# A Mamba-2 layer with a routed expert layer: a reordered preparation, and three expert tiles beside the first chunk

## The chip, the core and the metric

One NeuronCore of a Trainium2 chip. The metric is the time of the program on the device in microseconds (us), the median of several runs. A profiled execution gives the trace; its span runs from the first to the last instruction, and is a little shorter than its time.

## The reference

Input are 2048 tokens of 128 channels. Cut to what matters:

```python
xn = layernorm(x)
# s: a Mamba-2 layer on rmsnorm(xn) * norm_w, with its residual
z, x_ssm, B, C, dt_raw = split(rmsnorm(xn) * norm_w @ in_proj_w.T)    # 256, 256, 128, 128, 4 columns
x_conv = silu(causal_conv4(x_ssm) + conv_b); dt = softplus(dt_raw + dt_bias)
h_t = h_{t-1} * exp(-exp(A_log) * dt_t) + (dt_t * x_conv_t) B_t       # 4 heads, state 64 x 128 each
y_t = h_t C_t + D * x_conv_t
s = xn + (y * silu(z)) @ out_proj_w.T
# g: each token goes to the one of 8 experts with the largest xn @ Wg + bg
g = silu(gelu(xn @ W1[e]) @ W2[e])                                     # 128 -> 512 -> 128
out = x + s * g
```

## The kernel before

The scan is done in 16 chunks of 128 tokens (NT), in matrix form: inside a chunk with a 128 x 128 matrix of decays per head, between chunks with a state. The experts' tokens are sorted into 23 tiles of 128 (NJ): each tile belongs to one expert, its rows are gathered from DRAM by an indirect DMA, and its results are scattered back by another.

Every engine has its own program, and the order of its work is written out by hand; semaphores join them. There are three stages.

**Preparation.** Tokens are normalised (`xq`) and transposed in four groups of 512 (`xqT`, lines 340 to 371). TensorE (PE) then makes, in this order: the 12 small columns of each token (4 for dt, 8 router logits; `small_products`, 32 matmuls with 12 columns each, lines 345 to 349), the gates z (`gates(0)` to `gates(3)`, lines 383 to 403), the tokens' ranks within their expert (lines 398, 399), the sums of log decays (lines 408 to 417), and the keys of the scan (`read_keys`, four groups, line 390). VectorE (DVE) does softplus and the routing from line 989 to 1135, a chain of small operations; the rows of log decays are copied at line 1087 and spread at lines 686, 855 and 1095. ScalarE (ACT) does Silu of the gates (line 664), then eight exponentials `decay_matrices(0..7)` of two chunks each (line 691), each after `log_decays` on PE, which sums into four banks (`QUAD`) and adds the mask `never` as the last summand (lines 421 to 430). Between them lie the first convolutions: PE `conv_inputs` (line 353), ACT `last_tap` (line 670), DVE `conv_taps` (three operations, line 1121), ACT `conv_tanh` (line 726), DVE `conv_out` (line 1211).

**The loop.** `step(n)` handles chunk n: PE `chunk_output` (lines 498, 502), `transpose_inputs` (466), `scores` (474), `chunk_state` (485) and `project_out` (541); DVE `outputs`, `gated`, `inputs`, `decayed_scores` (1149), `next_state` (1197), `with_tokens` (1203). Beside it runs a given number of expert tiles. `TILES` gives it: two in steps 0 to 10, one in step 11, none in steps 12 to 15. A tile on PE is `hidden(j+1)` (line 445, 8 instructions), `back(j)` (line 454, 8 instructions) and `transpose_in(j+2)` (line 435); ACT does Gelu (711) and two copies (707, 718). `X_AT` says beside which step each later convolution is computed, `KEYS_AT` when DVE makes the decayed keys of chunks 11 to 15 (line 1241), `SECOND` which chunk is prepared as a second one in a step. From chunk 11 on (`LATE`) the output comes in another form (`late_output`, lines 506 to 527).

**The end.** When all scatters have landed, the expert results are loaded in four groups (lines 319, 790), ACT does Silu (793), and DVE's `finish(k)` multiplies and adds the input (1253, 1255) for four groups of four chunks, of which the last waits for the last projection. SyncE (SP) stores each group (322).

Of the kernel before, what the change touches and what calls it, by code (L numbers as in the profile page):

```python
# [5 lines left out]
F32 = mybir.dt.float32  # L6
# [6 lines left out]
P = 128  # L13
# [3 lines left out]
NH = 4  # L17
# [43 lines left out]
RANK = NT * NSM  # L61
# [11 lines left out]
KEYS_AT = {3: 11, 6: 12, 8: 13, 9: 14, 10: 15}  # L73

QUAD = (0, 1, 4, 5)

KEY_BANK = (6, 7, 2, 2)
# [9 lines left out]
def mamba_moe(nc, x, w_in, w_out, w1, w2, consts, out):  # L87
    with ExitStack() as ctx:
# [13 lines left out]
        def c(name):  # L102
# [76 lines left out]
        w_bc = x_w[:, 1, 0:D]  # L179
# [3 lines left out]
        state_d = sb("state_d", [P, DI])  # L183
        yo = sb("yo", [P, 2, 2, P])
# [15 lines left out]
        pair_a = ctx.enter_context(nc.psum_tensor("pair_a", [P, 2, 512], F32))  # L200
        single = [ctx.enter_context(nc.psum_tensor(f"bank{i}", [P, 512], F32)) for i in (2, 3)]
        pair_b = ctx.enter_context(nc.psum_tensor("pair_b", [P, 2, 512], F32))
        single += [ctx.enter_context(nc.psum_tensor(f"bank{i}", [P, 512], F32)) for i in (6, 7)]
        pairs = [pair_a, pair_b]
        bank = [pair_a[:, 0, :], pair_a[:, 1, :], single[0][:], single[1][:], pair_b[:, 0, :], pair_b[:, 1, :],
                single[2][:], single[3][:]]
# [12 lines left out]
        xqT_ps, xqT_done, xqT_dve, small_ps = (sem(n) for n in ("xqT_ps", "xqT_done", "xqT_dve", "small_ps"))  # L219
# [22 lines left out]
        out_done = [sem(f"out_done{i}") for i in range(NG)]  # L242
        gate_done, out_stored = sem("gate_done"), sem("out_stored")
        u_done = [sem(f"u_done{i}") for i in range(NG)]
# [33 lines left out]
        def _(sp):  # L278
# [41 lines left out]
            for g in range(NG):  # L320
                sp.wait_ge(out_done[g], 1)
                sp.dma_start(out_tiles[:, group(g), :], xn[:, group(g), :]).then_inc(out_stored, 16)
            sp.wait_ge(out_stored, 16 * NG)

        @block.tensor
        def _(pe):
# [13 lines left out]
            def transpose_group(g, b):  # L340
                for t in range(g * GT, (g + 1) * GT):
                    ins = tr(bank[b][:, t % GT * P:(t % GT + 1) * P], xq[:, t, :], ident[:])
                ins.then_inc(xqT_ps, 1)

            def small_products(g):
                for t in range(g * GT, (g + 1) * GT):
                    ins = mm(bank[2][:, t * NSM:(t + 1) * NSM], tokens_T(t * P, P), w_s[:, WDT:WDT + NSM],
                             start=True, stop=True)
                return ins
# [5 lines left out]

            pe.wait_ge(ident_ready, 2)
            pe.wait_ge(xqa_done, 4)
# [24 lines left out]

            def gates(g):
                for h in range(2):
                    ins = mm(pairs[g % 2][:, h, :], w_s[:, WZ + h * P:WZ + (h + 1) * P], tokens_T(g * GP, GP),  # L385
                             start=True, stop=True)
                ins.then_inc(z_ps, 1)
# [931 lines left out]
```

## Time and profile before

| | before |
|---|---|
| median of 3 runs | 149.15 us (149.12 to 149.26) |
| the profiled execution: time, span | 149.22 us, 147.5 us |
| mean granted clock of PE | 0.983 |
| busy: PE, DVE, ACT, POOL | 133.4, 107.0, 81.4, 68.8 us |
| first `chunk_state` (end of the preparation) | starts at 51.84 us |
| first expert result loads (end of the scatters) | issue at 134.69 us |

PE's clock has two levels, 1.2 and 2.4 GHz; the granted clock of a stretch is the share of 2.4 GHz that it had. All times in the text are from the start of the span.

### The profile page before, as it was taken

What the parts mean: (1) busy time and instruction counts of PE and PEld (TensorE: products, weight loads), DVE (VectorE), ACT (ScalarE), POOL (GpSimd) and SP (SyncE); (2) the same over time, 40 slices, a digit from 0 to 9 for tenths busy, and PEclk for the clock granted to TensorE, in tenths of its full rate; (3) what the DMA queues carried; (4) which work ended last, traced back from release to release, by engine and by line L of the source; (5) the groups of instructions that cost most, each with busy time, mean ns of one, the idle gap of its engine ahead of it and who ended that gap; (6) DMA issues with size and microseconds to landing.
All of it is one profiled execution on the core that took longest, in us unless ns stands there. A gap on an engine that the chain in (4) does not pass through costs nothing.

```text
span 147.5 us, 3173 instructions
## 1 busy us (share of the span) xinstructions
PE 133.4 (90%) x1001; PEld 102.0 (69%) x1003; DVE 107.0 (73%) x315; ACT 81.4 (55%) x198; POOL 68.8 (47%) x101
## 2 busy tenths in 40 slices
PE   6999997978878599989999999999999997999980
PEld 2349743523223488878989898998988987988860
DVE  0788559596822959976867969679879775796692
ACT  3088446877768598553647273646457462670320
POOL 7437995010760305473657474746555633264000
PEclk9999789999999999999999999999999999999997
DMA  4993002678993133434354443343333420001944
GB/s 108 382 431 127 0 0 94 228 202 193 258 308 121 18 76 92 154 78 117 96 184 107 111 125 89 128 108 110 103 118 102 110 37 20 18 22 50 252 142 142
DMA packets 13743, 19.03 MB, mean 129 GB/s; under 512 B 1664, under 2 KB 8384, under 8 KB 13472
## 3 DMA queue, kind: packets, MB, share of 16 engines
q1 hardware_dynamic: 9872, 13.72, 31.5%
q0 software_dynamic: 1744, 4.07, 9.5%
q10 hardware_dynamic: 2112, 1.05, 2.5%
q8 instruction: 8, 0.13, 0.4%
q14 instruction: 7, 0.06, 0.1%
HBM read 15.19 MB, written 3.64 MB: 128 GB/s over the span
## 4 chain that ended last, share of the span: by engine, by line
PE 58%; DVE 21%; ACT 7%; DMA 7%; issue 4%; SPq 0%; DVEq 0%
PE bank L454 13%; PE pair_a L445 11%; PE bank L502 4%; PE pair_a L385 4%; PE bank L353 3%; PE pair_b L485 3%; ACT L L691 3%; DMA xs<-x 3%; PE pair_b L541 3%; DVE cv L1121 3%; PE bank L498 2%; DMA L<-f_rows 2%; PE pair_a L426 2%; PE bank L466 2%; DVE xn L1253 2%
## 5 line engine op out<-in xcount | busy, mean ns | idle before, releaser
L865 POOL DMA_INDIRECT f_rows<-f_t,tok_out x23 | 23.1, 1004 | 35.9 <-ACT f_t L718 35.9
L860 POOL DMA_INDIRECT xg<-xn_rows,tok_in x23 | 23.2, 1007 | 18.0 <-DVE tok_out L1135 6.9
L454 PE MATMUL bank<-w_s,hT 128*128 x184 | 25.5, 282 | 0.0
L445 PEld LDWEIGHTS pair_a<-xgT,w_t 128*128 128x128 f32 x184 | 22.9, 192 | 3.3 <-issue 1.6
L445 PE MATMUL pair_a<-xgT,w_t 128*128 128x128 f32 x184 | 24.7, 278 | 0.0
L454 PEld LDWEIGHTS bank<-w_s,hT 128*128 128x128 f32 x184 | 22.3, 192 | 2.1 <-issue 2.1
L1121 DVE SCALAR_TENSOR_TENSOR cv<-bank,half_w,cv 128x384 f32<-128x384 f32 (+3 forms) x30 | 19.2, 643 | 5.1 <-ACT cv L670 4.4
L711 ACT ACTIVATE hT<-pair_a 128x512 f32<-128x512 f32 x23 | 13.7, 596 | 10.7 <-PE pair_a L445 10.6
L707 ACT ACTIVATE xgT<-pair_a 128x128 f32<-128x128 f32 x23 | 6.3, 277 | 20.4 <-PE pair_a L435 20.4
L701 ACT ACTIVATE x_w<-x_dt,sm 128x64 f32<-128x64 f32 x60 | 15.8, 343 | 1.7 <-DVE x_dt L1142 1.7
L1149 DVE TENSOR_TENSOR L<-L,pair_b 128x512 f32<-128x512 f32 x15 | 10.3, 685 | 5.5 <-PE pair_b L474 5.4
L334 PE MATMUL bank<-zeros 128*128 128x512 bf16 x30 | 9.0, 468 | 1.5 <-POOL zeros L798 1.5
L848 POOL TENSOR_SCALAR xn<-xq,st 128x128 f32<-128x128 f32 x16 | 9.7, 627 | 0.8 <-DVE st L953 0.8
L485 PE MATMUL pair_b<-x_w,xq 128*128 128x256 f32 x30 | 9.2, 390 | 0.8 <-ACT x_w L701 0.8
L1211 DVE SCALAR_TENSOR_TENSOR cv<-th_flat,cv 128x384 f32<-128x384 f32 (+1 forms) x10 | 5.7, 578 | 5.3 <-ACT th_flat L726 5.3
L466 PE MATMUL bank<-ident,cv 128*128 128x128 f32 x32 | 6.2, 276 | 2.5 <-DVE cv L1211 2.0
L353 PE MATMUL bank<-xqT,w_s 128*128 128x387 f32 (+1 forms) x20 | 8.5, 514 | 0.0
L1197 DVE SCALAR_TENSOR_TENSOR state<-state,sm,pair_b 128x64 f32<-128x64 f32 x40 | 8.5, 275 | 0.0
L670 ACT ACTIVATE cv<-bank,half_b,half_w 128x384 f32<-128x384 f32 (+1 forms) x10 | 6.9, 691 | 2.7 <-PE bank L353 2.7
L334 PEld LDWEIGHTS bank<-zeros 128*128 128x128 bf16 x30 | 3.4, 116 | 6.2 <-issue 4.4
L1163 DVE SCALAR_TENSOR_TENSOR r_y<-cv,d_col,bank 128x128 f32<-128x128 f32 x24 | 7.2, 341 | 0.7 <-PE bank L525 0.7
L502 PE MATMUL bank<-L,x_dt 128*64 128x128 f32 x88 | 7.2, 285 | 0.0
(212 smaller groups left out, 266.5 us busy)
## 6 DMA issues: line engine op xcount, KB each, us to landing
w_t<-w SPq DMA_DIRECT2D x23, 256.0 KB, 2.8
w_s<-w SPq DMA_DIRECT2D x2, 1024.0 KB, 7.6
late_k<-ec_rows SPq DMA_DIRECT2D x1, 1280.0 KB, 10.7
xn_rows<-xn POOLq DMA_DIRECT2D x1, 1024.0 KB, 5.4
ecum<-ec_rows SPq DMA_DIRECT2D x4, 256.0 KB, 5.8
out<-xn SPq DMA_DIRECT2D x4, 256.0 KB, 2.2
xs<-x SPq DMA_DIRECT2D x2, 256.0 KB, 4.0
xs<-x ACTq DMA_DIRECT2D x2, 256.0 KB, 4.4
```

Source lines behind the costliest of these rows:

```text
L334: mm(bank[b], zeros[:, 0:P], zeros[:], start=True, stop=True)
L353: mm(bank[b][:, 0:halo + size], w_s[:, WX + h * P:WX + (h + 1) * P], tokens_T(at - halo, halo + size), start=True, stop=True).then_inc(x_p ...
L445: ins = mm(bank[j % 2][:, h * P:(h + 1) * P], w1_t[:, j % 4, h * P:(h + 1) * P], xgT[:, j % 3, :], start=True, stop=True)
L454: ins = mm(bank[3][:, 0:D], hT[:, j % 2, h, :], w2_s[:, bass.ds(expert[j] + h * D, D)], start=(h == 0), stop=(h == HC - 1))
L485: mm(bank[5][:, 0:DI], xq[:, n, :], x_w[:, n % 4, :], start=True, stop=True).then_inc(s_ps, 1)
L502: ins = mm(bank[6][half:half + HD, h // 2 * P:(h // 2 + 1) * P], x_dt[:, n % 6, h * HD:(h + 1) * HD], L[:, n * NH + h, :], start=True, sto ...
L701: ins = a(x_w[:, n % 4, h * HD:(h + 1) * HD], x_dt[:, n % 6, h * HD:(h + 1) * HD], ACT.Copy, scale=sm[:, 9, n * NH + h:n * NH + h + 1])
L711: a(hT[:, j % 2, :, :], bank[j % 2].rearrange("p (h t) -> p h t", h=HC), ACT.Gelu_apprx_tanh)\
L860: g.indirect_dma_start(xg[:, j % 4, :], None, xn_rows, bass.IndirectOffsetOnAxis(tok_in[:, j:j + 1], 0))\
L865: g.indirect_dma_start(f_rows, bass.IndirectOffsetOnAxis(tok_out[:, j:j + 1], 0), f_t[:, j % 4, :], None)\
L1121: v.scalar_tensor_tensor(out=u, in0=src[:, halo + skip - back:halo + size - back], scalar=half_w[:, h * K + k:h * K + k + 1], in1=u, op0=A ...
L1149: v.tensor_tensor(L[:, n * NH:(n + 1) * NH, :], L[:, n * NH:(n + 1) * NH, :], bc(bank[4 if n else 3][:, 0:P].unsqueeze(1), [P, NH, P]), AL ...
```

## The change

In the preparation, `small_products` goes: the 12 small columns are made transposed, with the last 32 columns of the weights (SC) as the stationary operand and 512 tokens as the moving one, four products into four strips of 32 partitions of one bank; DVE copies the result in two halves, and PE transposes it back in four pieces. The gates of group 0 come first, at places where the small products were, and the scaling of the weights `w_s[:, 0:WX]` goes from DVE to POOL. The eight banks form four pairs; the decay matrices rotate over three of them (`PAIR`), with the mask written first. The rows of log decays are copied and spread in two parts, the first being that of group 0, and before DVE's last routing steps; the inverse permutation of the routing (line 592) has another bank. Of the keys, groups 0 and 1 stay in the preparation, and groups 2 and 3 go to the ends of steps 2 and 7 (`KEY_STEP`).

In the loop, `TILES` becomes three in step 0, two in steps 1 to 10, none in steps 11 to 15. The third tile stands at the end of step 0. The last two convolutions move from steps 6 and 7 to steps 5 and 6, and the decayed keys of chunks 12 to 15 from steps 6, 8, 9, 10 to steps 8, 9, 10, 11.

At the end, the last group is finished and stored in two parts, three chunks and then the last one, whose projection gets a bank of its own.

The core of the diff:

```diff
-TILES = [2] * 11 + [1] + [0] * 4
+TILES = [3] + [2] * 10 + [0] * 5
-X_AT = {0: (2, 0), 1: (2, 1), 3: (3, 0), 4: (3, 1), 6: (4, 0), 7: (4, 1)}
+X_AT = {0: (2, 0), 1: (2, 1), 3: (3, 0), 4: (3, 1), 5: (4, 0), 6: (4, 1)}
-KEYS_AT = {3: 11, 6: 12, 8: 13, 9: 14, 10: 15}
-QUAD = (0, 1, 4, 5)
-KEY_BANK = (6, 7, 2, 2)
+KEYS_AT = {3: 11, 8: 12, 9: 13, 10: 14, 11: 15}
+PAIR = (0, 2, 1, 0, 2, 1, 0, 2)
+GATE_PAIR = (3, 2, 0, 2)
+KEY_BANK = (6, 7, 7, 7)
+KEY_STEP = {2: 2, 7: 3}
...
 # PE, preparation
             transpose_group(0, 0)
             keep_busy(3)
-            pe.wait_ge(w_scaled, 1)
+            pe.wait_ge(wz_scaled, 1)
             pe.wait_ge(xqT_done, 1)
-            small_products(0)
+            gate(0, 0)
...
             transpose_group(3, 5)
-            pe.wait_ge(xqT_done, 2)
-            small_products(1)
+            gate(0, 1).then_inc(z_ps, 1)
+            pe.wait_ge(w_scaled, 1)
             pe.wait_ge(xqT_dve, 1)
-            small_products(2)
             pe.wait_ge(xqT_done, 3)
-            small_products(3).then_inc(small_ps, 1)
-            pe.wait_ge(wz_scaled, 1)
+            for g in range(NG):
+                ins = mm(bank[0][g * SC:(g + 1) * SC, :], w_s[:, WCOLS - SC:WCOLS], tokens_T(g * GP, GP), start=True, stop=True)
+            ins.then_inc(smallT_ps, 1)
...
+            for k in range(GT):
+                if k % 2 == 0:
+                    pe.wait_ge(smallT_copied, k // 2 + 1)
+                ins = tr(bank[2][:, k * P:(k + 1) * P], rows[:, k * P:(k + 1) * P], ident[:])
+            ins.then_inc(small_ps, 1)
-            gates(0)
+            gates(1)
             pe.wait_ge(wT_done, 1)
             mm(bank[3][:, 0:D], wT[:, 1, :], wT[:, 0, :], start=True, stop=True).then_inc(w_bc_ps, 1)
-            gates(1)
+            gates(2)
...
+            pe.wait_ge(z_done, 2)
+            gates(3)
+            pe.wait_ge(w_bc_done, 1)
+            read_keys(0)
...
+            def masks(k):
+                if k == 2:
+                    pe.wait_ge(rows_copied, 2)
+                elif k > 2:
+                    pe.wait_ge(L_done, k - 2)
+                for half in range(2):
+                    mm(pairs[PAIR[k]][:, half, :], ident_bf[:], never[:].rearrange("p h t -> p (h t)"), start=True, stop=False)
             def log_decays(k):
-                if k:
-                    pe.wait_ge(L_done, 2 * k)
...
 # PE, after the sums of log decays: masks(0), masks(1), log_decays(0), read_keys(1), masks(2), masks(3),
 # log_decays(1), conv_inputs(0, 0, 6), the inverse permutation, masks(4), masks(5), log_decays(2),
 # conv_inputs(0, 1, 7), the expert words, masks(6), masks(7), log_decays(3), conv_inputs(1, 0), (1, 1)
...
 # PE, step(n)
                 if n in X_AT:
                     c, h = X_AT[n]
                     pe.wait_ge(tap, 3 * (2 * c + h))
+                    if n - 1 in KEY_STEP:
+                        pe.wait_ge(v_done, KEY_STEP[n - 1] + 1)
                     conv_inputs(c, h, 7)
+                if n in KEY_STEP:
+                    c, h = X_AT[n - 1]
+                    pe.wait_ge(tap, 3 * (2 * c + h + 1))
+                    read_keys(KEY_STEP[n])
                 if len(js) > 2:
                     tile(js[2], lambda: None)
...
 # ACT, order of the decay matrices
-            keys_to_sbuf(0)
-            keys_to_sbuf(1)
+            act.wait_ge(small_const, 2)
             decay_matrices(0)
             decay_matrices(1)
-            keys_to_sbuf(2)
-            act.wait_ge(small_const, 2)
+            keys_to_sbuf(1)
+            decay_matrices(2)
             last_tap(0, 0)
+            decay_matrices(3)
+            decay_matrices(4)
             last_tap(0, 1)
-            decay_matrices(2)
-            decay_matrices(3)
-            keys_to_sbuf(3)
-            decay_matrices(4)
             decay_matrices(5)
             act.wait_ge(tok_step, 1)
             conv_tanh(0, 0)
+            decay_matrices(6)
             last_tap(1, 0)
-            decay_matrices(6)
             conv_tanh(0, 1)
             decay_matrices(7)
...
 # DVE, after the tile table te (L1073)
+            def segments(n, ks):
+                dve.wait_ge(rows_ps, n + 1)
+                cols = slice(ks.start * P, ks.stop * P)
+                v.tensor_copy(rows[:, cols], bank[2 if n else 3][:, cols]).then_inc(rows_copied, 1)
+                dve.wait_ge(rows_copied, n + 1)
+                for h in (2, 3):
+                    v.tensor_scalar(seg_r[:, ks, h, :], rows.rearrange("p (k t) -> p k t", k=NG)[:, ks, :], end_h[:, 1, h:h + 1],
+                                    end_h[:, 0, h:h + 1], ALU.mult, ALU.add).then_inc(seg_dve, 1)
+            segments(0, slice(0, 1))
+            segments(1, slice(1, NG))
...
 # the end
+        parts = [group(g) for g in range(NG - 1)] + [slice(LAID, NT - 1), slice(NT - 1, NT)]
             finish(NG - 1)
+            finish(NG)
```

## Rows read from the trace of the kernel before

**Rows 1.** The page, busy time of PE: us, share of the span, instructions.
```profile
PE 133.4 (90%) x1001; PEld 102.0 (69%) x1003; DVE 107.0 (73%) x315; ACT 81.4 (55%) x198; POOL 68.8 (47%) x101
```
**Rows 2.** The chain of waits in order of time: start us, length us, what.
```profile
13.74 2.58 PE bank L347 x24
...
16.79 3.21 PE pair_a L385 x4
...
24.91 1.72 PE pair_b L385 x4
...
27.58 1.05 PE bank L415 x32
...
51.84 0.67 PE pair_b L485 x2
...
52.73 0.89 PE pair_a L445 x8
...
54.21 1.09 PE bank L454 x8
```
**Rows 3.** Stretches: us, busy us by engine (instructions), granted PE clock, DMA.
```profile
17.00:18.00 1.00, 1.00 (x2) 0.34 (x1) 0.97 (x6) 0.48 (x2) 1.00 (x3) 0.50 0.00 0
```
**Rows 4.** The same view, ten microseconds of the loop.
```profile
70.00:80.00 10.00, 10.00 (x85) 9.14 (x84) 7.32 (x25) 5.89 (x21) 6.26 (x7) 1.00 0.42 113
```
**Rows 5.** Instructions in order of time, preparation: start, length, engine, [idle before, releaser].
```profile
10.97 1.05 POOL L842 TENSOR_SCALAR xq<-xs,st 128x128 f32<-128x128 f32 x1 [2.12 <-DVE st L941]
...
16.36 0.23 DVE L990 TENSOR_TENSOR sm<-bank,cst 128x64 f32<-128x64 f32 x1 [2.04 <-PE bank L347]
...
22.09 0.29 DVE L1027 COPY r_y<-bank 128x128 f32<-128x128 f32 x1 [1.44 <-PE bank L399]
...
26.25 0.17 DVE L1073 TENSOR_SCALAR te<-te_f 128x23 int32<-128x23 f32 x1
...
27.70 1.28 ACT L680 ACT_TABLE_LOAD   x1
...
28.66 0.69 DVE L1087 COPY hT<-bank 128x512 f32<-128x512 f32 x1 [1.34 <-PE bank L415]
...
29.39 1.52 ACT L686 ACTIVATE L<-hT,end_h 128x512 f32<-128x512 f32 x2
```
**Rows 6.** The same view, ACT from its first decay exponential to the second tanh.
```profile
32.92 1.02 ACT L691 ACTIVATE L<-pair_a 128x1024 f32<-128x1024 f32 x1 [1.05 <-PE pair_a L428]
...
36.35 1.57 ACT L670 ACTIVATE cv<-bank,half_b,half_w 128x512 f32<-128x512 f32 x2 [1.00 <-PE bank L353]
...
47.09 0.62 ACT L726 ACTIVATE th_flat<-cv 128x512 f32<-128x512 f32 x1
```
**Rows 7.** Waits: engine, line, waited for: us in total, times, longest.
```profile
ACT L L691 <- PE pair_a L428: 3.9, 4, 1.3
```
**Rows 8.** Groups by line and shape: count, busy us, mean ns, idle before.
```profile
L1188 DVE COPY state<-pair_b 128x256 f32<-128x256 f32 x1 | 0.4, 425 | 1.0 <-PE pair_b L485 1.0
...
L855 POOL TENSOR_SCALAR hT<-hT,end_s 128x512 f32<-128x512 f32 x1 | 0.8, 753 | 5.2 <-DVE hT L1087 5.2
...
L675 ACT ACTIVATE vT<-bank 128x512 f32<-128x512 f32 x4 | 2.3, 591 | 0.0
```
**Rows 9.** Instructions in order of time, the loop.
```profile
58.08 0.28 ACT L707 ACTIVATE xgT<-pair_a 128x128 f32<-128x128 f32 x1 [0.41 <-PE pair_a L435]
...
65.44 0.68 PE L541 MATMUL pair_b<-wo,yo 128*128 128x128 f32 x4 [0.59 <-DVE state L1197]
...
114.29 0.52 PEld L541 LDWEIGHTS pair_b<-wo,yo 128*128 128x128 f32 x4 [0.33 <-DVE state L1197]
...
122.48 0.41 PE L466 MATMUL bank<-ident,cv 128*128 128x128 f32 x2 [1.09 <-DVE cv L1211]
```
**Rows 10.** Instructions in order of time, the end.
```profile
138.05 1.15 ACT L793 ACTIVATE L<-L 128x512 f32<-128x512 f32 x2 [6.06 <-DMA L<-f_rows]
...
144.20 0.69 DVE L1255 TENSOR_TENSOR xn<-xn,xs 128x512 f32<-128x512 f32 x1
```

More of the change, by code:

```diff
@@ L198, in mamba_moe @@
         f_all = L[:, 0:NT, :]
[L200 to L206, printed above, removed]
+        pair_a, pair_c, pair_b, pair_d = pairs = [ctx.enter_context(nc.psum_tensor(f"pair_{p}", [P, 2, 512], F32)) for p in "acbd"]
+        bank = [pair[:, k, :] for pair in pairs for k in range(2)]
         load_first, load_cst, load_w, load_wo = (sem(n) for n in ("load_first", "load_cst", "load_w", "load_wo"))
@@ L319, in _ @@
                 sp.dma_start(f_all[:, group(g), :], f_tiles[:, group(g), :]).then_inc(f_in[g], 16)
[L320 to L323, printed above, removed]
+            for k, at in enumerate(parts):
+                sp.wait_ge(out_done[k], 1)
+                sp.dma_start(out_tiles[:, at, :], xn[:, at, :]).then_inc(out_stored, 16)
+            sp.wait_ge(out_stored, 16 * len(parts))
         @block.tensor
@@ L341, in transpose_group @@
                 for t in range(g * GT, (g + 1) * GT):
+                    if g == 0:
+                        pe.wait_ge(xqa_done, t + 1)
                     ins = tr(bank[b][:, t % GT * P:(t % GT + 1) * P], xq[:, t, :], ident[:])
                 ins.then_inc(xqT_ps, 1)
[L345 to L349, printed above, removed]
             def conv_inputs(c, h, b):
@@ L354, in conv_inputs, with gate, gates @@
                    start=True, stop=True).then_inc(x_ps, 1)
+            def gate(g, h):
+                return mm(pairs[GATE_PAIR[g]][:, h, :], w_s[:, WZ + h * P:WZ + (h + 1) * P], tokens_T(g * GP, GP),
+                          start=True, stop=True)
+            def gates(g):
+                gate(g, 0)
+                gate(g, 1).then_inc(z_ps, 1)
             pe.wait_ge(ident_ready, 2)
-            pe.wait_ge(xqa_done, 4)
             transpose_group(0, 0)
             keep_busy(3)
-            pe.wait_ge(w_scaled, 1)
+            pe.wait_ge(wz_scaled, 1)
             pe.wait_ge(xqT_done, 1)
-            small_products(0)
+            gate(0, 0)
             pe.wait_ge(xq_done, 2)
@@ L586, in _ @@
             log_decays(0)
-            read_keys(2)
             pe.wait_ge(cum_exp, 1)
+            read_keys(1)
+            masks(2)
+            masks(3)
+            pe.wait_ge(seg_act, 4)
+            pe.wait_ge(seg_dve, 4)
+            pe.wait_ge(seg_pool, 2)
+            log_decays(1)
+            pe.wait_ge(v_done, 1)
+            conv_inputs(0, 0, 6)
+            pe.wait_ge(v_done, 2)
             pe.wait_ge(inv_in, 3)
             for t in range(NT):
-                ins = mm(bank[3][:, 0:2 * NJ], hot_lo[:, t, :], tok_hi[:, t, :, :].rearrange("p a j -> p (a j)"),
+                ins = mm(bank[7][:, 0:2 * NJ], hot_lo[:, t, :], tok_hi[:, t, :, :].rearrange("p a j -> p (a j)"),
                          start=(t == 0), stop=(t == NT - 1))
             ins.then_inc(inv_ps, 1)
-            for h in range(2):
-                pe.wait_ge(v_done, h + 1)
-                conv_inputs(0, h, 6 + h)
-            log_decays(1)
-            pe.wait_ge(v_done, 3)
-            read_keys(3)
-            log_decays(2)
+            masks(4)
+            masks(5)
+            log_decays(2)
+            pe.wait_ge(tok_step, 1)
+            conv_inputs(0, 1, 7)
+            pe.wait_ge(words_done, 1)
+            word = [pe.value_load(words[0:1, k:k + 1], min_val=0, max_val=(E ** WORD - 1) * HID) for k in range(WORDS)]
+            masks(6)
+            masks(7)
+            log_decays(3)
             pe.wait_ge(tap, 3)
             conv_inputs(1, 0, 6)
-            log_decays(3)
             pe.wait_ge(tap, 6)
@@ L663, in gates @@
                 act.wait_ge(z_ps, g + 1)
-                a(zs[:, :, g * GP:(g + 1) * GP], pairs[g % 2][:], ACT.Silu).then_inc(z_done, 1)
+                a(zs[:, :, g * GP:(g + 1) * GP], pairs[GATE_PAIR[g]][:], ACT.Silu).then_inc(z_done, 1)
             def last_tap(c, h):
```

130 lines of the change are left out of this document (64 added, 66 removed).

## Prediction

> **What bounds the kernel now.** I read the page first: PE is busy for 90% of the span [rows 1]. The chain of waits in order of time says where that binds. From 52 us on nearly every piece is PE's, and ten microseconds in the middle of the loop are PE busy without a gap, at the full clock, while DVE has 2.7 us to spare [rows 4]. So whatever is added to PE in steps 1 to 10 is paid in full, and there are few bubbles to fill: four waits of PE there matter [rows 9]. The preparation is different. It lasts until the first chunk state at 51.84 [rows 2], a third of the span, and its chain passes between PE, DVE and ACT. One part of it is PE at half clock: four passes of gates took 3.21 us behind the small products, and the same four 1.72 later [rows 2]; the granted clock between was 0.50, 1.2 GHz [rows 3]. Its last third is ACT: from the first decay exponential at 32.92 to the second tanh at 47.09 ACT has 14.2 us, and waits in it [rows 6, 7]. At the end ACT waits 6.06 us for the expert results to come back [rows 10].
>
> **Start of the preparation.** The 24 later small products took 2.58 us [rows 2]. In their place stand the second half of gates(0), two passes, 0.86 (half of 1.72), and four products of 512 columns in four strips. Those are 4096 columns in passes of 32 partitions, as many as the 32 instructions of L415, which went in 1.05 [rows 2]; side by side like those they cost 1.05, one after the other four times 0.86. I take 1.05, as the output strips are laid out alike. Then two half copies of 0.42 each on DVE [rows 8], overlapped with the transposes back, about 1.2 in all. So DVE's first softplus operation, at 16.36 before [rows 5], comes at about 16.8: 0.45 later. The scaling of the weights on POOL, 0.75 by a 512-column operation of that engine [rows 8], lies before POOL's 2.12 us of waiting [rows 5], and its first reader, gate(0, 0), starts near 10.9; without that cover PE would wait up to 0.75.
>
> Behind it PE runs gates(1), the key weights' product and gates(2), 3.7 us at full clock, and the rank products come at 20.5. Before, DVE waited 1.44 for them, until 22.09 [rows 5]; now its own series ends at about 21.1, and the routing goes on there, 1.0 earlier. The tile table, done at 26.4 [rows 5], is done at 25.4. PE has meanwhile made gates(3) and keys 0 and starts the rows of log decays at 25.0; DVE takes the first part at once and the second by 26.9, where before it began at 28.66 after 1.34 of waiting [rows 5]. This moves DVE's last routing steps behind 2.4 us of copies and spreads that formerly stood partly before them; the permutation still ends about 1.1 us earlier than before, by the 1.0 gained and the wait saved.
>
> **Decay matrices.** ACT spreads the second part in 1.2 (1.52 for 512 columns each [rows 5]), to 28.2, loads its table for 1.28 [rows 5], and after two short exponentials, half a microsecond by estimate, begins the decay exponentials at 30.0 instead of 32.92. From there to the second tanh ACT has the same work less one key copy of 0.59 [rows 8], and before it waited there 3.8: 3.9 less the first wait of 1.05, plus 1.00 [rows 6, 7]. Three pairs with the masks laid first let PE go ahead of ACT. The waits can fall to 0 or stay 3.8. Walking the three queues I find 1.3: decay_matrices(4) and last_tap(0, 1) still wait for PE, which is behind the permutation, and the reading of four words by PE now stands in the open. The second tanh then starts at 47.09 - 2.92 - 0.59 - 2.5 = 41.1, with 0.4 for the words, 41.5. What follows it is unchanged, so the first chunk state comes 5.6 us earlier; bounds 3.1 (all waits stay) and 6.9.
>
> **The third tile.** Hidden and back products are 0.89 and 1.09 [rows 2], a transpose 0.1. Because the next step's hidden product follows the transpose at once, PE also waits for the copy between, 0.41 and 0.28 on ACT [rows 9], about 0.5 in all. That is 2.6; PE's wait of 0.59 for the state in step 1 goes into it [rows 9]. Cost 2.0; no less than 1.1 even if DVE's other waits absorb some, no more than 2.6. DVE's convolution of step 1 stands before that wait, so it isn't late.
>
> **Keys in steps 2 and 7.** Two passes of 512 columns each: 0.86 by the gates' rate, twice 1.7. PE has no gap there, so it is paid; its waits for the convolution taps and the key copies (0.59 on ACT) end half a step earlier.
>
> **Convolutions and decayed keys.** The last convolution used to end in step 9, where PE waited 1.09 for it, and DVE's crowded step 8 cost PE 0.33 [rows 9]. A step earlier, both go: -1.4. DVE then has taps in four steps running, which could cost back some tenths; I put nothing, since it has a quarter of its time free [rows 4].
>
> **Steps 10 and 11.** The total of tiles is the same: step 10 loses one hidden product and a transpose, 0.95, and step 11 a back product of 1.09. The latter is given back in part, because the last decayed keys come into step 11 on DVE, which the steps without tiles wait for: I take 0.5, bounds 0 and 1.09. The results' way through DRAM starts about 4 us earlier than before in step 11's terms, and DVE's first finish, behind ACT's wait [rows 10], no longer holds up chunk 14. PE sets the last projection all the same, so I count nothing for it.
>
> **The finish** becomes five pairs of operations for four; the last chunk alone is shorter than 0.69 [rows 10], but one pair more costs 0.25, and the smaller last store gives back about 0.3: -0.05.
>
> **Sum**, against the profiled execution of 149.22: -5.6 + 2.0 + 1.7 - 1.4 - 0.95 - 0.5 - 0.05 = -4.8, so 144.4. The median of the runs is 0.07 below that execution; I leave the forecast at 144.4.
>
> **Rivals.** *The waits of ACT stay.* If the three-pair rotation only moves them, because each log_decays still stands behind PE's masks and convolutions, 2.5 us of the gain go: 146.9. For it speaks that all ACT waits there were for PE [rows 7]; against it that a mask no longer has to follow its sum.
>
> *The clock falls again.* Before, it was whole until the small products had run, and half behind them [rows 2, 3]. Between 12 and 17 us PE still has transposes, a wait for DVE's copies, and four more transposes. If it falls once more as it did, the same work costs the same 1.5 (3.21 less 1.72 [rows 2]): 145.9. The Trainium skill, on the page TensorE: Matmul & The Clock Gate, section Part 4: PE-mode transpose, says that a transpose doesn't count as PE activity the way a matmul does. By that rule it would fall and the time would be the 145.9 of this rival. The trace neither shows nor excludes it, since transposes and narrow products stood together there.
>
> *The other side: slower.* The gain outside the preparation is negative: 2.0 + 1.7 - 1.4 - 0.95 - 0.5 - 0.05 = +0.8. If the clock stays at 1.2 GHz not for one stretch but from the small products to the rows of log decays, each of PE's passes there doubles: gate halves and gates(1) to (3) 6.0, strips 1.05, keys 0 0.86, rows 1.05, so +9.0, less some 2 of waiting that PE has anyway: 7 us, and 151.4. It decides from 4.8 us of lost clock on. The trace speaks against it: after the one drop the clock came back under gates alone.
>
> **How the numbers follow.** The forecast has 0.58, the waits 0.19, the clock's single fall 0.12, both of these together (148.4) 0.03, the slower case 0.08, of which 0.02 for a loss of about two thirds that size, which ends near no change. A measurement here tells about 0.2%, 0.3 us. Faster 0.92, same 0.02, slower 0.06. The range takes in the bounds of the large term and the two middle rivals: low 142.5 (prep bound 6.9 with a cheaper tile), high 147.5.
>
> **What the profile will show.** Right: no granted clock of 0.5 between 16 and 20 us; first decay exponential near 30.0; first chunk state near 46.2; step 1 begun 3.6 earlier than before, the loop's gain down to 2.8 by step 3 and 2 by step 8, and up again by steps 9 and 11; no wait of PE before the transposes of chunk 13. Wrong: decay exponentials with the old waits between; strips that run one after the other (2.4 more, at the head of every chain); a PE that waits for DVE in steps 5 to 7; a step 11 as long as before.

## The result, and the profile after

The changed kernel takes 147.44 us (median; 145.75 to 148.86) where the kernel before takes 149.13 (147.39 to 150.0) beside it: a ratio of 0.9895, 95% interval 0.9859 to 0.9931, faster by about 1%. The forecast was 144.4. Both kernels' runs differ by up to 2% with their mean granted clock (before: seven of 20 at 147.4 to 147.9, the others at 149.1 to 150.0), which is why the intervals are wide. The profiled execution after took 147.18 us, its span is 145.5.

The page of after, busy time of each engine, against [rows 1]; then stretches of it (us, busy us of PE, PEld, DVE, ACT and POOL with instructions, granted PE clock, DMA share, GB/s), against [rows 3]:

```profile
PE 131.2 (90%) x981; PEld 99.1 (68%) x983; DVE 109.7 (75%) x321; ACT 82.4 (57%) x200; POOL 71.4 (49%) x103
```

```profile
17.00:18.00 1.00, 1.00 (x3) 0.40 (x3) 0.90 (x6) 0.32 (x2) 1.00 (x2) 1.00 0.00 0
42.00:44.00 2.00, 0.14 (x1) 0.00 (x0) 1.54 (x3) 1.31 (x2) 1.58 (x2) 1.00 1.05 294
44.00:46.00 2.00, 0.53 (x3) 0.37 (x4) 0.92 (x2) 0.28 (x1) 0.49 (x1) 1.00 1.02 352
46.00:48.00 2.00, 2.00 (x12) 2.00 (x11) 1.09 (x2) 1.45 (x6) 0.51 (x1) 0.56 0.42 119
48.00:50.00 2.00, 2.00 (x10) 1.82 (x10) 0.68 (x2) 1.99 (x3) 0.00 (x0) 0.59 0.07 8
```

The half clock that [rows 3] showed behind the small products is gone. But a new one stands at 46 to 50 us, and ahead of it PE has almost nothing to do for three microseconds, while the DMA engines are full (shares of 1.05 and 1.02). The chain of waits of after says what held the start of the loop, and PE's instructions in order of time show it from the other side:

```profile
14.68 1.04 PE pair_a L384 x8
...
36.84 1.06 POOL xg L892
38.22 7.51 DMA xg<-xn_rows,tok_in
46.72 1.71 PE pair_a L457 x8
```

```profile
40.62 1.53 PE L352 MATMUL pair_d<-xqT,w_s 128*128 128x387 f32 x3
44.93 0.30 PE L447 MATMUL pair_a<-ident,xg 128*128 128x128 f32 x1 [2.79 <-DMA xg<-xn_rows,tok_in]
45.77 0.33 PE L447 MATMUL pair_a<-ident,xg 128*128 128x128 f32 x1 [0.54 <-DMA xg<-xn_rows,tok_in]
...
46.51 1.92 PE L457 MATMUL pair_a<-xgT,w_t 128*128 128x128 f32 x8
...
48.65 1.06 PE L495 MATMUL pair_b<-x_w,xq 128*128 128x256 f32 x2
```

PE came to its first expert transpose at 42.1, where the forecast's 5.6 makes it 41.7, and the rows of its tile weren't there: the first gather, issued at 36.84, was awaited until 44.93, and the second, issued at 38.22, took 7.51 us. Before, PE came there at 47.29 and waited for nothing. The gathers had been issued from 37.13 on, and the DMA engines were idle again by 46:

```profile
44.00:46.00 2.00, 1.55 (x11) 0.56 (x12) 0.69 (x1) 1.48 (x3) 0.00 (x0) 1.00 0.75 265
46.00:48.00 2.00, 1.62 (x7) 0.65 (x5) 0.26 (x1) 1.83 (x3) 0.14 (x1) 1.00 0.00 0
```

```profile
47.29 0.41 PE L435 MATMUL pair_a<-ident,xg 128*128 128x128 f32 x2
```

The first chunk state of the changed kernel starts at 48.65: 3.2 earlier than before [rows 2], where 5.6 was forecast.

The preparation up to that point went nearly by the forecast. DVE and ACT, in order of time:

```profile
17.10 0.23 DVE L1024 TENSOR_TENSOR sm<-pair_c,cst 128x64 f32<-128x64 f32 x1 [0.60 <-PE pair_c L392]
...
25.98 0.28 DVE L1115 COPY hT<-pair_c 128x128 f32<-128x128 f32 x1
...
35.05 0.21 DVE L1168 COPY tok_f<-pair_d 128x46 f32<-128x46 f32 x1 [1.32 <-PE pair_d L618]
```

```profile
30.34 1.01 ACT L721 ACTIVATE L<-pair_a 128x1024 f32<-128x1024 f32 x1
...
41.77 0.63 ACT L756 ACTIVATE th_flat<-cv 128x512 f32<-128x512 f32 x1
```

The first softplus operation was forecast at 16.8 (17.10), the first decay exponential at 30.0 (30.34), the second tanh at 41.5 (41.77) [rows 5, 6]. The first copy of the rows of log decays (25.98) came right behind the tile table, which was forecast for 25.4. ACT's waits for the sums, 3.9 before [rows 7], are 1.4 in all; 1.3 was the forecast:

```profile
ACT L L721 <- PE pair_a L439: 0.8, 1, 0.8
ACT L L721 <- PE pair_c L439: 0.6, 1, 0.6
```

In the loop and at the end these rows matter; PE first, where [rows 9] showed its waits before, then DVE and POOL near the end:

```profile
58.67 1.13 PE L457 MATMUL pair_a<-xgT,w_t 128*128 128x128 f32 x8 [0.46 <-ACT xgT L737]
...
71.94 1.02 PE L396 MATMUL pair_d<-xqT,state_d 128*128 128x512 f32 x2
72.80 0.39 PE L457 MATMUL pair_a<-xgT,w_t 128*128 128x128 f32 x2
...
131.53 0.67 PE L495 MATMUL pair_b<-x_w,xq 128*128 128x256 f32 x2 [0.35 <-DVE state L1234]
...
134.08 0.67 PE L495 MATMUL pair_b<-x_w,xq 128*128 128x256 f32 x2 [0.41 <-DVE state L1234]
```

```profile
128.35 1.14 DVE L1285 TENSOR_TENSOR late_k<-late_k,vT 128x512 f32<-128x512 f32 x1
...
131.51 1.12 DVE L1285 TENSOR_TENSOR late_k<-late_k,vT 128x512 f32<-128x512 f32 x1
```

```profile
128.29 0.63 POOL L912 TENSOR_TENSOR state_d<-state,sm 128x256 f32<-128x256 f32 x1
131.47 0.61 POOL L912 TENSOR_TENSOR state_d<-state,sm 128x256 f32<-128x256 f32 x1 [2.55 <-DVE state L1234]
```

Against the kernel before, chunk 1's output (line 508 in the changed kernel, 498 in the one before) starts 0.2 earlier, chunk 3's 0.2 earlier, chunk 7's 0.4 later, chunk 10's 1.1 earlier, and the last finish ends 1.5 earlier. The forecast had 3.6 at chunk 1 and 2.8 at chunk 3. So the loop began 2.4 us too late and lost one more to the half clock there; what it gave and took behind that is near the forecast.

### The profile page after: what moved, and what is told of

Same layout as the page of the kernel before. It is cut to its first block, busy times and chain, and to the rows that moved or that the text cites. A ratio compares the mean times of both kernels' runs of the same rounds, so it can differ in the third digit from the quotient of the medians.

```text
span 145.5 us, 3155 instructions
## 1 busy us (share of the span) xinstructions
PE 131.2 (90%) x981; PEld 99.1 (68%) x983; DVE 109.7 (75%) x321; ACT 82.4 (57%) x200; POOL 71.4 (49%) x103
## 3 DMA queue, kind: packets, MB, share of 16 engines
q10 hardware_dynamic: 2112, 1.05, 2.6%
## 4 chain that ended last, share of the span: by engine, by line
PE 65%; DVE 18%; DMA 8%; issue 4%; ACT 2%; POOL 1%; SPq 0%; DVEq 0%; POOLq 0%
PE pair_c L466 16%; PE pair_a L457 15%; DMA xg<-xn_rows,tok_in 5%; PE pair_d L512 4%; PE pair_b L495 4%; PE pair_d L352 3%; PE pair_d L508 3%; DMA xs<-x 3%; PE pair_b L551 2%; PE pair_c L476 2%; PE pair_b L484 2%; PE pair_d L396 2%; PE pair_a L447 2%; DVE bn L939 2%; DVE late_k L1285 1%
## 5 line engine op out<-in xcount | busy, mean ns | idle before, releaser
L466 PE MATMUL pair_c<-w_s,hT 128*128 x184 | 25.5, 282 | 0.0
L466 PEld LDWEIGHTS pair_c<-w_s,hT 128*128 128x128 f32 x184 | 22.3, 191 | 2.2 <-issue 2.2
L1164 DVE SCALAR_TENSOR_TENSOR cv<-pair_d,half_w,cv 128x384 f32<-128x384 f32 (+3 forms) x30 | 19.3, 642 | 4.3 <-ACT cv L698 3.6
L495 PE MATMUL pair_b<-x_w,xq 128*128 128x256 f32 x30 | 9.6, 402 | 0.8 <-DVE state L1234 0.8
L337 PE MATMUL pair_d<-zeros 128*128 128x512 bf16 x30 | 8.7, 453 | 1.5 <-POOL zeros L827 1.5
L447 PE MATMUL pair_a<-ident,xg 128*128 128x128 f32 x23 | 6.4, 276 | 3.3 <-DMA xg<-xn_rows,tok_in 3.3
L352 PE MATMUL pair_d<-xqT,w_s 128*128 128x387 f32 (+1 forms) x20 | 9.0, 531 | 0.1
L1201 DVE TENSOR_TENSOR r_y<-pair_d,ecum 128x256 f32<-128x256 f32 x10 | 4.2, 419 | 6.3 <-PE pair_d L512 6.3
L1185 DVE TENSOR_TENSOR x_dt<-pair_c,sm 128x256 f32<-128x256 f32 x16 | 6.7, 417 | 2.9 <-PE pair_c L476 2.9
L748 ACT ACTIVATE f_t<-pair_c 128x128 f32<-128x128 f32 x23 | 6.3, 272 | 2.2 <-PE pair_c L466 2.2
L698 ACT ACTIVATE cv<-pair_d,half_b,half_w 128x384 f32<-128x384 f32 (+1 forms) x10 | 6.9, 691 | 0.7 <-PE pair_d L352 0.7
## 6 DMA issues: line engine op xcount, KB each, us to landing
late_k<-ec_rows SPq DMA_DIRECT2D x1, 1280.0 KB, 10.7
```

The lines of the kernel that those rows point to most:

```text
L337: mm(bank[b], zeros[:, 0:P], zeros[:], start=True, stop=True)
L352: mm(bank[b][:, 0:halo + size], w_s[:, WX + h * P:WX + (h + 1) * P], tokens_T(at - halo, halo + size), start=True, stop=True).then_inc(x_p ...
L466: ins = mm(bank[3][:, 0:D], hT[:, j % 2, h, :], w2_s[:, bass.ds(expert[j] + h * D, D)], start=(h == 0), stop=(h == HC - 1))
L495: mm(bank[5][:, 0:DI], xq[:, n, :], x_w[:, n % 4, :], start=True, stop=True).then_inc(s_ps, 1)
L1164: v.scalar_tensor_tensor(out=u, in0=src[:, halo + skip - back:halo + size - back], scalar=half_w[:, h * K + k:h * K + k + 1], in1=u, op0=A ...
```

## The experiments

Each kernel is the changed one with the edit shown, unless it says otherwise. Times are medians; the ratio is of mean times, to the kernel before, run beside them. The median of that kernel was itself 149.14 beside e1 to e4, 147.71 beside e5 to e8 and 149.18 beside e9 to e12, and the intervals reach half a per cent each way, so where less than 1 us is in question the traces decide. In the diffs `...` stands for lines and expressions left out.

| run | us (lowest to highest) | ratio, 95% interval |
|---|---|---|
| e1_late_load_later | 147.12 (146.26 to 148.28) | 0.9899 [0.9854, 0.9944] |
| e2_fill_wait | 146.56 (145.31 to 147.07) | 0.9845 [0.9784, 0.9907] |
| e3_old_tiles | 146.31 (144.87 to 147.04) | 0.9833 [0.9767, 0.9899] |
| e4_before_late_load_later | 149.17 (147.54 to 149.36) | 1.0013 [0.9966, 1.006] |
| e5_spread_broadcasts | 147.36 (145.97 to 150.44) | 0.992 [0.9872, 0.9969] |
| e6_early_keys | 146.42 (145.17 to 147.3) | 0.9869 [0.9802, 0.9935] |
| e7_keys_in_prep | 144.92 (144.09 to 145.94) | 0.9787 [0.9726, 0.9847] |
| e8_old_tiles_fill | 145.21 (143.97 to 145.68) | 0.9792 [0.9731, 0.9853] |
| e9_spread_by_heads | 144.66 (144.47 to 144.72) | 0.9727 [0.9673, 0.978] |
| e10_spread_old_tiles | 143.8 (143.41 to 144.35) | 0.968 [0.9623, 0.9738] |
| e11_spread_old_tiles_keys | 142.12 (142.02 to 142.69) | 0.9561 [0.9507, 0.9615] |
| e12_all_early_keys | 142.36 (142.03 to 142.69) | 0.9574 [0.9519, 0.9629] |

**e1: the load of late_k later.** The theory is that the gathers land late because SP's broadcasts of decays (`ecum` in six loads, `late_k` in one of 1.25 MB) lie beside them.

```diff
...
-            sp.dma_start(late_k[:], bc(...)).then_inc(late_in, 16)
             for j in range(4, NJ):
                 sp.wait_ge(h_ps, j - 3)
                 load_w1(j)
+                if j == 6:
+                    sp.dma_start(late_k[:], bc(...)).then_inc(late_in, 16)
```

> The changed kernel with one edit: the 1.25 MB broadcast of the late keys' decays (late_k) is issued by SyncE after the seventh weight tile instead of before the loop. Theory (the first gathers share the DMA engines with the broadcasts, and PE waits for them, which also costs it its clock): the first gather lands near 40 to 41 instead of 44.9, PE's transposes no longer wait for a DMA, the first chunk state comes near 46.5 instead of 48.7, no half clock between 46 and 50, and the time falls by 2 to 3 us, to about 145. Rival (a gather takes 8 us by itself just there, or something else is due at 45 us as well): less than 0.5 us.

The expectation failed: 0.3 us by the medians, the ratio unchanged. The chain of waits has two gathers now:

```profile
38.41 6.39 DMA xg<-xn_rows,tok_in
...
56.52 8.77 DMA xg<-xn_rows,tok_in
```

The first is a little shorter. With the six loads of `ecum` in the block, the engines are still at 1.04 from 40 to 42 us and at 0.59 up to 44. PE still waits 2.08, and the half clock stays. The second is new: `late_k` is now issued at 54.54, and PE waits 1.61 for a gather at 65.33. (The profiled execution took 148.23, 1.1 more than the median.) So neither the theory nor its rival was decided; the edit was too small.

**e2: idle matmuls in the gap.** This tells the wait from the clock.

```diff
             pe.wait_ge(L_done, 7)
+            keep_busy(12, 3)
             transpose_in(0)
```

> The changed kernel with twelve idle matmuls of 512 columns on zeros put in front of the first expert transpose, where PE waits for the gathers (2.6 us of filling in 2.8 us of waiting); nothing else. Theory (the half clock from 46.4 to 49.6 follows from PE's idle stretch, and costs about 0.8 us at the first chunk state and more in step 0): the granted clock there stays at 1.0, the first chunk state comes 0.7 earlier, and the time falls by 0.7 to 1.5 us. Rival (the clock falls by the transposes and narrow products ahead, or its fall is hidden by the DMA wait): no change within 0.3 us, or 0.3 slower.

The clock theory held. Stretches of e2, and PE up to its first chunk state:

```profile
46.00:48.00 2.00, 1.63 (x16) 1.42 (x14) 1.39 (x3) 1.50 (x6) 0.66 (x1) 1.00 0.51 149
48.00:50.00 2.00, 2.00 (x18) 1.83 (x20) 1.08 (x3) 1.99 (x3) 0.00 (x0) 1.00 0.54 97
```

```profile
42.03 2.75 PE L337 MATMUL pair_c<-zeros 128*128 128x512 bf16 x12
45.06 0.33 PE L447 MATMUL pair_a<-ident,xg 128*128 128x128 f32 x1 [0.28 <-DMA xg<-xn_rows,tok_in]
45.72 0.33 PE L447 MATMUL pair_a<-ident,xg 128*128 128x128 f32 x1 [0.33 <-DMA xg<-xn_rows,tok_in]
...
47.97 0.67 PE L495 MATMUL pair_b<-x_w,xq 128*128 128x256 f32 x2 [0.37 <-ACT x_w L732]
```

The granted clock is 1.00 throughout. The gathers land when they did (the two transposes start at 45.06 and 45.72, in the changed kernel at 44.93 and 45.77). Chunk 2's state, the first that comes behind all of step 0, starts at 61.03 instead of 62.09, so the half clock cost 1.06 us. First the changed kernel, then e2:

```profile
62.09 0.60 PE L495 MATMUL pair_b<-x_w,xq 128*128 128x256 f32 x2
```

```profile
61.03 0.60 PE L495 MATMUL pair_b<-x_w,xq 128*128 128x256 f32 x2
```

**e3: the old distribution of tiles.**

```diff
-TILES = [3] + [2] * 10 + [0] * 5
+TILES = [2] * 11 + [1] + [0] * 4
```

> The changed kernel with the old distribution of tiles (two beside chunks 0 to 10, one beside chunk 11) and all else of the change. Theory of the forecast (the third tile costs 2.0 in step 0 and steps 10 and 11 give back 1.45 and an earlier end of the scatters): 0.5 us faster to 0.5 us slower. Rival from the trace of the changed kernel (steps 11 to 15 were bound by DVE and gave back 0.7 at the end, so that the new distribution loses): 0.8 to 1.5 us faster. A third: with the end bound by the scatters' way through DRAM, the old distribution is 1 us slower or more.

1.1 us faster than the changed kernel by the medians. From the first chunk state (48.30 in e3, 48.65 in after) to that of chunk 14 (132.71, 134.08) it takes 84.41 us instead of 85.43: the third tile in step 0 costs 1.0 more than the end gives back. The rival held.

**e4: the kernel before, with e1's edit.**

> The kernel before with the same later issue of the late_k broadcast as in the other run. Theory (before, the gathers had landed when PE came to them at 47.3, so their time was hidden): no change within 0.3 us of the kernel before. Rival (the broadcasts slow the weights or the gathers of the first steps in the kernel before too): 0.5 us faster or more.

No change, as expected: before, no gather was waited for. Its profile, of a run at 147.56 us, also shows something about the kernel before: here the clock did not fall behind the small products, where it was 0.50 in [rows 3].

```profile
16.00:18.00 2.00, 2.00 (x10) 1.22 (x10) 1.58 (x9) 0.53 (x2) 2.00 (x4) 1.00 0.00 0
18.00:20.00 2.00, 2.00 (x7) 0.89 (x6) 1.93 (x8) 1.39 (x2) 2.00 (x4) 1.00 0.00 0
```

**e5: the broadcasts spread.** Only the first part of `ecum` is loaded before the loop. The rest follows in pieces behind the weights of later tiles, `late_k` by chunk.

```diff
...
+            load_ecum(0, 0)
+            load_ecum(0, 1)
+            after_tile = {4: (load_ecum, 1, 0), 5: (load_ecum, 1, 1), 6: (load_late, 11), 8: (load_ecum, 2, 0), 9: (load_ecum, 2, 1),
+                          11: (load_late, 12), 13: (load_late, 13), 15: (load_late, 14), 17: (load_late, 15)}
             for j in range(4, NJ):
                 sp.wait_ge(h_ps, j - 3)
                 load_w1(j)
+                if j in after_tile:
+                    load, *which = after_tile[j]
+                    load(*which)
```

> The kernel after, but of the broadcast loads that SP issues before the loop only the first part of ecum (0.46 MB by the same row lengths) stays; the other two parts of ecum and the four pieces of late_k are issued one at a time behind the weights of later tiles. Same bytes, same work on every engine. Theory (the first gathers of expert rows land late because 2.6 MB of broadcasts lie in the same engines from 38 to 46 us): they land by about 41 to 42, PE reaches its first expert transpose without a wait, granted clock stays 1.00 from 46 to 50, first chunk state near 46.5 instead of 48.65, and the run is 2 to 3 us faster than the kernel after: 144.5 to 145.5. Rival (a gather takes 6 to 8 us whatever lies beside it, or what is put into the loop slows the gathers there): the wait of about 2.8 stays or new gather waits show up in steps 2 to 8, and the time stays within 0.5 us of 147.4.

Half of each came true. PE in order of time:

```profile
41.82 0.38 PE L456 MATMUL pair_a<-ident,xg 128*128 128x128 f32 x2
...
46.36 0.67 PE L504 MATMUL pair_b<-x_w,xq 128*128 128x256 f32 x2 [0.75 <-ACT x_w L740]
...
64.86 0.33 PE L456 MATMUL pair_a<-ident,xg 128*128 128x128 f32 x1 [3.01 <-DMA xg<-xn_rows,tok_in]
```

The first transposes wait for nothing, and the first chunk state starts at 46.36, against a forecast of 46.2: without the broadcasts the preparation brings what it was said to bring. But a later gather, which the chain of waits shows with 10.16 us, lay beside the piece of `late_k` that SP issued at 52.68, in rows of 512 bytes, and a piece of `ecum` issued at 58.26. PE waited 3.01 for it, and the clock fell to half behind that wait:

```profile
54.66 10.16 DMA xg<-xn_rows,tok_in
```

```profile
66.00:68.00 2.00, 2.00 (x9) 1.69 (x8) 0.48 (x1) 0.67 (x1) 1.70 (x2) 0.50 0.65 148
```

The profiled execution is a long one, 149.39 against the median of 147.36, and no trace shows the wait in a shorter one. By the median all that was gained in the preparation was lost again in the loop; e9, which changes nothing but the later loads, says the same.

**e9: late_k in four pieces by head**, with rows of 2560 bytes, behind tiles 8 to 11, and the last part of `ecum` behind tiles 14 and 16. The diff is against e5; the load of one head itself is left out.

```diff
-            after_tile = {4: (load_ecum, 1, 0), 5: (load_ecum, 1, 1), 6: (load_late, 11), 8: (load_ecum, 2, 0), 9: (load_ecum, 2, 1),
-                          11: (load_late, 12), 13: (load_late, 13), 15: (load_late, 14), 17: (load_late, 15)}
+            after_tile = {4: (load_ecum, 1, 0), 5: (load_ecum, 1, 1), 8: (load_late, 0), 9: (load_late, 1), 10: (load_late, 2),
+                          11: (load_late, 3), 14: (load_ecum, 2, 0), 16: (load_ecum, 2, 1)}
```

> As the run with spread broadcasts, the tiles of the kernel after, but late_k comes in four pieces by head (rows of 2560 bytes instead of 512), behind the weights of tiles 8 to 11, and the last part of ecum behind tiles 14 and 16. Theory (the first gathers land in time once the broadcasts are gone from 38 to 46 us; the later gather that landed after 10.16 us was held by the one piece of late_k in short rows issued at 52.68): first chunk state at 46.4 again, no gather wait of PE in the loop, no half clock, and the kernel keeps its 2.3 us against the kernel after: ratio to the kernel before 0.973 to 0.977. Rival (any broadcast beside gathers in the loop holds them): a wait of 1 us or more for a gather at 57 to 72 us, and a ratio above 0.982.

The theory held: the ratio is 0.9727, at the edge of the 0.973 to 0.977 expected, and PE has no wait for a gather. From e9, first PE's start of the loop and chunk 2's state, then what the view of the gathers' tile says of their time from issue to landing (minimum, median and maximum; 3.0, 3.6 and 8.0 in the changed kernel):

```profile
41.93 0.38 PE L456 MATMUL pair_a<-ident,xg 128*128 128x128 f32 x2
...
46.47 0.67 PE L504 MATMUL pair_b<-x_w,xq 128*128 128x256 f32 x2 [0.75 <-ACT x_w L740]
...
59.54 0.60 PE L504 MATMUL pair_b<-x_w,xq 128*128 128x256 f32 x2
```

```profile
DMA to landing us min/median/max: 2.6/3.3/4.2
```

With every operation of the change in place, only the loads being issued elsewhere, it takes 144.66 us. The forecast for the change was 144.4. Row length, piece size and place were changed together here, so which of them spared the later gather isn't told apart.

**e6: the last decayed keys a step earlier**, out of the steps without tiles.

```diff
-KEYS_AT = {3: 11, 8: 12, 9: 13, 10: 14, 11: 15}
+KEYS_AT = {3: (11,), 8: (12,), 9: (13, 14), 10: (15,)}
...
```

> The kernel after, but the decayed keys of chunk 14 are made in step 9 together with those of 13, and those of chunk 15 in step 10 instead of step 11, so that DVE has none left in the steps without tiles. Theory (part of what steps 10 and 11 gave back was lost again because DVE's keys beside POOL's operations delay the state that PE waits for): steps 12 to 14 lose 0.8 us less against the kernel before, and the time falls by 0.5 to 0.8. Rival (steps 9 and 10 have no room on DVE, so the loss only moves): no change within 0.3 us.

PE's waits of 0.35 and 0.41 for the state are gone; chunk 14's state (L495) starts at 133.63 instead of 134.08 and the span is 0.5 shorter. That is the low end of the theory, and by the ratios (0.9869 against 0.9895) not told from nothing. The theory had 0.8 less lost in steps 12 to 14; a wait of 0.31 for DVE that came in step 11 is the other side of it.

**e7: keys 2 and 3 back in the preparation**, in PE's gap.

```diff
-KEY_BANK = (6, 7, 7, 7)
-KEY_STEP = {2: 2, 7: 3}
+KEY_BANK = (6, 7, 2, 3)
+KEY_STEP = {}
...
             pe.wait_ge(L_done, 7)
+            read_keys(2)
+            read_keys(3)
             transpose_in(0)
             transpose_in(1)
+            pe.wait_ge(v_done, NG)
             transpose_inputs(0)
...
             decay_matrices(7)
+            keys_to_sbuf(2)
+            keys_to_sbuf(3)
```

> The kernel after, but the keys' groups 2 and 3 are read before the first expert transpose, as in the kernel before, in PE's gap of 2.8 us, and copied by ACT behind its last decay exponentials; steps 2 and 7 lose their two passes each. Theory (the keys cost 0.86 in each of those steps where PE has no gap, and would be free in the gap behind the late gathers): the loop loses 1.7 us, the granted clock after 46 us stays up because PE isn't idle for 2.8 us, worth up to 0.8 more, and the time falls by 1.5 to 2.5. Rival (PE's wait for ACT's copies of the keys takes the place of the gap): it falls by 1.0 or less.

By the ratios 1.6 us, by the spans 1.8 (143.7): the theory. The wait before the first transpose shrinks from 2.79 to 1.17, the clock stays at 1.00 from 46 to 50, and the first chunk state is only 0.27 later (48.92).

**e8: e2 and e3 together.**

> The kernel after with two changes at once: the old TILES (two tiles in steps 0 to 10, one in step 11) and twelve idle matmuls of 512 columns, from PE, before its first expert transpose. Theory: the two gains are of different places (steps 0 and 10 to 14; the clock of 46 to 50 us) and add up, 1.1 and 0.9, so about 2.0 us under the kernel after: 145.3 to 145.7 by the medians. Rival (the old distribution lets the clock loss be absorbed, or the tail hides it): no more than 1.2 us under the kernel after.

By the spans 2.0 (143.5), by the medians 2.2, by the ratios 1.5. From the first chunk state to that of chunk 14, e8 takes 84.05 us (48.07 to 132.12) and e2 85.05 (47.97 to 133.02), 1.0 less, as e3 against the changed kernel: they add up.

**e10 to e12: e9 with e3's edit, then e7's too, then e6's too** (the list that the expectations speak of is e9, e10, e11, e12).

> The kernel before this one in the list, with the old TILES (two tiles in steps 0 to 10, one in step 11). Theory (the new distribution loses 1.1 us, whatever the preparation does): another 1.0 to 1.2 us, ratio 0.966 to 0.970. Rival (with the gathers in time the third tile costs no more than it gives back): no change.

> The kernel before this one in the list, with the keys' groups 2 and 3 read in the preparation, before the first expert transpose, and not in steps 2 and 7. Now PE has no gap of 2.8 us there, so the two reads delay the first chunk state: by 1.88 us of PE, less the 2.1 us that PE waits in pieces (0.80, 0.59, 0.75) up to the first chunk state, and ACT's two copies of 0.59 lie before its work for the first tile. Theory: 1.2 to 1.7 later at the first chunk state, 1.7 less in the loop, so 0 to 0.5 us gained. Rival (the pieces of waiting take all of it): 1.5 us gained.

> The kernel before this one in the list, with the decayed keys of chunk 14 in step 9 and of chunk 15 in step 10. In the earlier run with this edit PE's waits of 0.35 and 0.41 for the state in steps 12 and 13 were gone, and a wait of 0.31 for DVE in step 11 had come. Theory: 0.3 to 0.5 us gained. Rival: with one tile in step 11 DVE has room there, so nothing within 0.2 us.

e10 takes 143.8, 0.9 less than e9 and 1.2 less by the spans (141.7 and 142.9): the old tiles are better with either placing of the loads (e3, e10). e11 takes 142.12, another 1.7, where its theory gave 0.5 at most and its rival 1.5. PE in e11:

```profile
42.53 1.88 PE L405 MATMUL pair_c<-xqT,state_d 128*128 128x512 f32 x4
44.24 0.38 PE L456 MATMUL pair_a<-ident,xg 128*128 128x128 f32 x2
45.09 0.44 PE L485 MATMUL pair_c<-ident,cv 128*128 128x128 f32 x2 [0.47 <-ACT vT L715]
...
47.24 0.67 PE L504 MATMUL pair_b<-x_w,xq 128*128 128x256 f32 x2 [0.38 <-ACT x_w L743]
```

From the last convolution product (41.77) to the first chunk state it is 5.47, in e10 5.27 (41.00 to 46.27). So 1.88 us of PE in the preparation cost 0.20: they fill the pieces of waiting that PE has there anyway, where in steps 2 and 7 there were none. e12 takes 142.36, no gain: with a tile in step 11 the late keys have their cover. e11 is the fastest of all that ran by the median, 4.4% under the kernel before; e12 isn't told from it.

## Why the prediction was partly wrong

The direction was right; the gain was a third of what was forecast. The time lay inside the range by 0.06 us, but by luck: the range reached so far up for ACT's waits and for a clock that falls behind the small products, and neither came. The terms, one by one:

**The step that failed** is "What follows it is unchanged, so the first chunk state comes 5.6 us earlier". What follows the second tanh is not only PE's and ACT's work but four gathers, and these did not move with it. Before, they were issued from 37.13 on and had ten microseconds; after, from 36.84 on, and PE asks for the first at 42.1. Beside SP's broadcasts they take up to 8.0 us. Before, that time was hidden behind ACT. The term measured -3.2, not -5.6. e5 and e9 took the broadcasts away and measured -5.5 and -5.4. What was missing splits by chunk 2's state (62.09 in after, 61.03 in e2, 59.54 in e9) into 1.06 of half clock behind PE's idle 2.79 and 1.49 of the wait itself. The prediction asked where a stall goes; it did not ask which transfer was hidden behind it. No rival had it.

A smaller miss fed it: "the permutation still ends about 1.1 us earlier". DVE had its operands ready 0.86 earlier, at 33.73 instead of 34.59, but on PE the sum over them now stands behind a convolution product, starts at 34.45 instead of 34.74, and DVE waits 1.32 for it (the row L1168). So the gathers were issued only 0.3 earlier. The tile table was 0.4 earlier and not 1.0.

**What held in the preparation.** The strips ran side by side (1.04, the row L384 of the chain; 1.05 was taken); ACT's waits went from 3.8 to 1.4; the scaling on POOL took 1.58 where 0.75 was taken, and was hidden. *The waits of ACT stay* is excluded by that, *the clock falls again* and *slower* by the granted clock: 1.00 from 14 to 20 us in the profile after and in all eleven experiments with this preparation. The mean granted clocks of the single runs say the same: it is 0.992 or more in all 36 runs of e2, e8 and e9 to e12, where the wait for the first gathers is filled or gone, and 0.977 to 0.988 in 19 of the 20 of the changed kernel. The preparation up to 20 us is common to all of them, so it isn't where the clock is lost. The Trainium skill, on the page TensorE: Matmul & The Clock Gate, section Part 4: PE-mode transpose, says that a transpose doesn't count as PE activity the way a matmul does. By that rule the prediction let the clock fall between the transposes; no run here shows that it did, at this place.

**The third tile**, +2.0: up to step 2, e9 and e10 differ by it alone. From the first chunk state to chunk 2's output e9 takes 17.43 us and e10 15.66: 1.8.

**Keys in steps 2 and 7**, 0.86 each: measured 0.86 from 71.94 to 72.80. The size was right; e11 shows that the place was wrong.

**Bubbles of steps 8 and 9**, -1.4: from chunk 7's output to chunk 10's the changed kernel gains 1.5 on the one before although 0.86 of keys lie there. Of these 2.4, 0.65 is the convolution product itself, which step 5 pays. That leaves 1.7.

**Steps 10 and 11**, -1.45 together: the mis-sized term. At chunk 10's output e9 is 1.97 behind e10, at the projection of chunk 10 0.44, and at the last state product 1.21. So 1.5 were given back, and 0.77 taken again by PE's two waits of 0.35 and 0.41 for DVE's state. The last two of DVE's late keys, one of them moved into step 11, took 1.14 and 1.12, where the first, in step 3, took 0.68, and each time POOL multiplied the state beside them. The Trainium skill, on the page SBUF — State Buffer, section SBUF: two separate sides, says that a VectorE operation with two SBUF inputs and a GpSimd operation that reads SBUF need the same pair of ports, and that the one that starts first keeps the other out to its end. These two rows agree: POOL began first, by 0.06 and 0.04, and DVE took 0.46 and 0.44 longer, most of POOL's 0.63 and 0.61. A third row doesn't settle it: at 122.31 DVE began ahead of POOL's multiplication, and both were longer, 0.88 and 0.99. Without these keys the waits are gone (e6).

**The finish**, -0.05: from chunk 15's gated output to DVE's last operation 3.33 us instead of 3.08, and from there to the end of the span 2.1 instead of 2.6, so -0.25.

**The sum** by these measurements: -5.4 + 1.8 + 1.7 - 1.7 - 0.8 - 0.25 = -4.65; e9 is 4.56 below 149.22. Adding the 1.06 and 1.49 back gives -2.1, and the profile after is 2.04 below. That e9 comes so near the forecast is in part luck: the steps 8 and 9 gave 0.3 more and the steps 10 and 11 0.65 less than their terms. The noise was under-rated too: 0.3 us was taken, and the 20 runs of the changed kernel spread over 3.1.

**How the broadcasts hold a gather.** In the profile after `late_k` is issued at 37.03 and lands 10.7 later, at 47.7; the gather issued at 38.22 has landed at 45.73, ahead of it. So it isn't queued behind the broadcast as a whole, but shares the engines with it. The Trainium skill, on the page DMA: Bandwidth & Descriptors, section Queues, rings and completion order, says that each DMA engine takes turns between its queues by packets; by that rule the two overlap, and the trace agrees.

## What to carry to other kernels

When a change pulls a stage forward by several microseconds, list the transfers that its first instructions need, with their issue and landing times, and ask what else fills the DMA engines in that stretch: what was hidden behind another wait becomes the wait. Bulk loads that are needed late belong behind the first loop iterations, in pieces, not before them; e5 shows that pieces can hold a gather there just as well, so the trace has to be read again for the later ones. Added PE work belongs where PE already waits in small pieces; there 1.88 us cost 0.20, and in a full step 1.72.

## What the runs showed of the hardware

- The granted clock fell to half behind waits of PE of 2.79 us (after, e6), 2.08 (e1), 3.01 (e5), and of 1.69 and 1.34 with one transpose between them (e3). It stayed 1.00 in e7 (1.17 and 0.82) and e9 (0.81, 0.59 and 0.75), and in the profile after also behind a wait of 1.79 that ended at 22.55, ahead of four passes of gates.
- One and the same preparation of the kernel before has its clock at 0.50 behind the small products in one profile (149.22 us) and at 1.00 in another (147.56, e4). The difference of 1.66 us is near the 1.5 that the prediction put on it, and seven of the 20 runs of before beside the changed kernel lie near the lower time. No profile of the preparation after shows a fall there. What decides it in the kernel before stays open. Against 147.56, e9 is 2.9 faster and e11 5.4, where it is 4.6 and 7.1 against 149.22.
- A gather of 128 rows landed in 2.6 to 4.2 us beside tile weights and pieces of 0.3 MB (e9), in up to 8.0 beside the broadcasts in one block, and in up to 9.8 in e5.
